# Edge loop written out, with three pairs of PSUM banks and TensorE's work done in pairs of chunks

**Trace summary.** How to read it: one execution, slowest core, us unless ns; L and a number is a source line. 1 busy time by engine, 2 the same in 40 slices (tenths; PEclk the granted TensorE clock), 3 DMA queues, 4 the chain that set the end, 5 groups by cost and what they waited for, 6 DMA issues and landing times. The chain is left out here.

```text
span 1008.0 us, 33754 instructions
## 1 busy us (share of the span) xinstructions
PE 913.9 (91%) x13132; PEld 543.3 (54%) x13132; DVE 827.0 (82%) x999; ACT 736.7 (73%) x900; POOL 139.1 (14%) x334
## 2 busy tenths in 40 slices
PE   1594988839999999999999999999999999998987
PEld 1573555515555555555555555555555555556965
DVE  4377799928999988999988999988999988994565
ACT  2354799727888888888888888888888888883035
POOL 1001000011212111212111212111222111210000
PEclk9998999959999999999999999999999999998989
DMA  3892011153344343344343344344344344332304
GB/s 79 187 244 72 3 45 45 45 135 96 108 119 115 95 125 98 104 118 116 95 122 100 95 123 118 96 115 109 94 117 125 96 110 113 94 95 72 97 22 146
DMA packets 89967, 103.35 MB, mean 103 GB/s; under 512 B 30016, under 2 KB 55872, under 8 KB 88768
## 3 DMA queue, kind: packets, MB, share of 16 engines
q1 hardware_dynamic: 87360, 98.48, 37.5%
q10 hardware_dynamic: 2304, 4.20, 1.2%
q0 software_dynamic: 256, 0.00, 0.0%
HBM read 73.29 MB, written 29.36 MB: 102 GB/s over the span
## 5 line engine op out<-in xcount | busy, mean ns | idle before, releaser
L812 DVE TENSOR_TENSOR big<-psum,rE 128x1024 f32<-128x1024 f32 x512 | 625.0, 1225 | 83.7 <-PE psum L749 79.4
L836 ACT ACTIVATE big<-big 128x1024 f32<-128x1024 f32 x512 | 537.0, 1063 | 123.8 <-DVE big L812 120.1
L749 PE MATMUL psum<-nodes,pick 114*128 114x512 f32 x1024 | 378.0, 451 | 19.3 <-DMA nodes<-x_d 18.6
L766 PE MATMUL psum<-big,wblk 128*32 128x128 f32 x8192 | 330.4, 279 | 0.6 <-ACT big L836 0.6
L766 PEld LDWEIGHTS psum<-big,wblk 128*32 128x32 f32 x8192 | 193.2, 109 | 164.3 <-issue 114.2
L749 PEld LDWEIGHTS psum<-nodes,pick 114*128 114x128 f32 x1024 | 153.8, 189 | 117.5 <-issue 101.9
L459 POOL TENSOR_TENSOR X<-Xf,X 128x512 fp32r<-128x512 f32 x32 | 41.2, 1288 | 486.0 <-ACT X L485 486.0
L721 POOL COPY wblk<-wE 32x64 f32 (+1 forms) x256 | 74.9, 293 | 176.7 <-PE psum L766 140.8
L470 PE MATMUL psum<-Wbg,x1s 128*64 128x128 f32 x256 | 55.8, 302 | 0.0
L468 PE MATMUL psum<-Wag,x1s 128*64 128x128 f32 x256 | 55.7, 302 | 0.0
L468 PEld LDWEIGHTS psum<-Wag,x1s 128*64 128x64 f32 x256 | 24.9, 137 | 46.5 <-issue 46.4
(11 more groups left out here) (144 smaller groups left out, 789.6 us busy)
## 6 DMA issues: line engine op xcount, KB each, us to landing
nodes<-x_d SPq DMA_DIRECT2D x64, 512.0 KB
x_d<-X SPq DMA_DIRECT2D x32, 512.0 KB, 2.7
nodes<-x_d SPq DMA_DIRECT2D x64, 256.0 KB
pick<-s_d SPq DMA_DIRECT2D x128, 64.0 KB
hT<-in_x SPq DMA_DIRECT2D x8, 512.0 KB, 5.2
adM_d<-big ACTq DMA_DIRECT2D x16, 256.0 KB, 3.7
s_d<-X SPq DMA_DIRECT2D x32, 128.0 KB, 2.6
big<-adM_d SPq DMA_DIRECT2D x16, 256.0 KB, 2.7
```

What stands on the lines that cost most here:

```text
L749: ins = pe.matmul(hbuf[c % 2][:, GB * D * j:GB * D * j + GB * D], pick[jh][0:R_END, P * t:P * t + P], nodes[jh][0:R_END, GB * D * tb:GB * ...
L766: ins = pe.matmul(psS[par][32 * a:32 * a + 32, D * hf:D * hf + D], wblk[:, blk:blk + 32], z[c % RING][:, GB * D * j + D * a:GB * D * j + D ...
L812: v.tensor_tensor(z[c % RING].rearrange("p (t g f) -> p t g f", g=GB, f=D), hbuf[c % 2].rearrange("p (t g f) -> p t g f", g=GB, f=D), r.un ...
L836: act.activation(z[c % RING], z[c % RING], ACT.Gelu).then_inc(g_ready, 1)
```

**Timings so far.**

| What | Value |
|---|---|
| median of 3 runs | 1007.1 us (1006.53 to 1007.25) |
| span of the profiled execution | 1008.0 us |
| busy PE, DVE, ACT, POOL | 913.9, 827.0, 736.7, 139.1 us |
| first and last scaling of the edge loop (line 812) begin | 219.9 and 912.0 us |
| 448 to 496 us of the span: busy PE, DVE, ACT | 47.94, 43.83, 40.91 us of 48 |
| granted TensorE clock in that stretch | 1.00 |

**Computes.**

```python
edge_feat = jnp.concatenate([ei, ej], axis=-1)          # (b, 64, 64, 256), every pair i, j
h = edge_feat @ We1 + be1
mu = jnp.mean(h, axis=-1, keepdims=True)
var = jnp.var(h, axis=-1, keepdims=True)
h = (h - mu) * jax.lax.rsqrt(var + LN_EPS) * ge + bge
h = jax.nn.gelu(h, approximate=False)
edge_out = h @ We2 + be2
messages = jnp.einsum('bij,bijd->bid', adjacency * (1.0 - jnp.eye(n)), edge_out)
node_input = jnp.concatenate([slots, messages], axis=-1)
delta = _mlp(node_input, Wn1, bn1, gn, bgn, Wn2, bn2)
return slots + delta
```

**Patch.** The loops over groups are written out on TensorE, VectorE and ScalarE. Gathered rows get three pairs of banks; the sums have one bank in place of two, and the operand of every group but the first shares the bank of the transposed sums, with waits for both. TensorE does two gathers, then two quarters of the operand (after chunks 1 and 3), then two weighings. ScalarE copies the sums of the group before after its Gelu of chunk 1, no longer of chunk 3, and the transposes come two chunks later.

```diff
@@ -59,8 +59,10 @@
 CK = JH * T // CT
 LAG = 4
 RING = 8
-OPERAND = {c: (c,) for c in range(GB)}
-TURN = 7
+HB = 3
+OWN = (0,) * 16
+OPERAND = {1: (0, 1), 3: (2, 3)}
+TURN = 9
 
 
 def constants():
@@ -443,7 +445,7 @@
                                  ).then_inc(s_out[k % 2], 16)
 
 
-        psX = bank[6]
+        psX = [bank[6], bank[7]]
         x1s_ready, x_psum, xf_ready, x_lo, x_out = map(sem, ("x1s_ready", "x_psum", "xf_ready", "x_lo", "x_out"))
 
         def copy_x(pool, g):
@@ -465,9 +467,9 @@
                 pe.wait_ge(x1s_ready, g + 1)
                 if not (isinstance(g, int) and g < 1):
                     pe.wait_ge(xf_ready, g)
-            pe.matmul(psX[0:N, D * a:D * a + D], x1s[:, N * a:N * a + N], wt["Wag"][:],
+            pe.matmul(psX[g > 0][0:N, D * a:D * a + D], x1s[:, N * a:N * a + N], wt["Wag"][:],
                       start=(a == 0), stop=True, skip_group_check=True)
-            ins = pe.matmul(psX[N:P, D * a:D * a + D], x1s[:, N * a:N * a + N], wt["Wbg"][:],
+            ins = pe.matmul(psX[g > 0][N:P, D * a:D * a + D], x1s[:, N * a:N * a + N], wt["Wbg"][:],
                             start=(a == 0), stop=True, skip_group_check=True)
             if a == GB - 1:
                 ins.then_inc(x_psum, 1)
@@ -480,9 +482,9 @@
                 act.wait_ge(s_out[par], 64 * (NC // 4))
             else:
                 act.wait_ge(x_out, g * 16 - 16)
-            act.copy(Xf[:], psX[:])
-
-            act.copy(Xhi[par], psX[:]).then_inc(xf_ready, 1)
+            act.copy(Xf[:], psX[g > 0][:])
+
+            act.copy(Xhi[par], psX[g > 0][:]).then_inc(xf_ready, 1)
 
         def store_x(sp, g, par):
 
@@ -658,8 +660,9 @@
 
         gsT = hT
         z = [big[:, CW * i:CW * i + CW] for i in range(RING)]
-        hbuf = [psum[:, CW * i:CW * i + CW] for i in range(2)]
-        psS, psT = bank[4:6], bank[7]
+        hbuf = [psum[:, CW * i:CW * i + CW] for i in range(HB)]
+        psS = bank[6]
+        psT = bank[7]
         op_in = [sem(f"op_in{i}") for i in range(JH)]
         w_blk, h_ready, z_ready, g_ready, sum_done, gs_ready, gsT_psum, gsT_ready = map(
             sem, ("w_blk", "h_ready", "z_ready", "g_ready", "sum_done", "gs_ready", "gsT_psum", "gsT_ready"))
@@ -741,112 +744,101 @@
                     if c % (CK // JH) == 0:
                         pe.wait_ge(op_in[jh], g * LOADS + LOADS)
                     k = g * CK + c
-                    if not (isinstance(k, int) and k < 2):
-                        pe.wait_ge(z_ready, k - 1)
+                    if k >= HB:
+                        pe.wait_ge(z_ready, k - HB + 1)
                     for j in range(CT):
                         t = t0 + j
                         tb = t // (T // TB)
-                        ins = pe.matmul(hbuf[c % 2][:, GB * D * j:GB * D * j + GB * D], pick[jh][0:R_END, P * t:P * t + P],
+                        ins = pe.matmul(hbuf[k % HB][:, GB * D * j:GB * D * j + GB * D], pick[jh][0:R_END, P * t:P * t + P],
                                         nodes[jh][0:R_END, GB * D * tb:GB * D * tb + GB * D], start=True, stop=True)
                     ins.then_inc(h_ready, 1)
 
-                def weigh(g, par, c):
-
+                def weigh(k):
+                    g, c = k // CK, k % CK
                     jh, t0 = chunk(c)
-                    pe.wait_ge(g_ready, g * CK + (c + 1))
+                    pe.wait_ge(g_ready, k + 1)
                     if c % (CK // JH) == 0:
                         pe.wait_ge(w_blk, g * (2 * Q) + Q * (jh + 1))
-                    if c == 0 and not (isinstance(g, int) and g < 2):
-                        pe.wait_ge(gs_ready, g - 1)
+                    if c == 0 and g >= 1:
+                        pe.wait_ge(gs_ready, g)
                     for j in range(CT):
                         t = t0 + j
                         hf = t // 8
                         for a in range(GB):
                             blk = ((jh * GB + a) * T + t) * 32
-                            ins = pe.matmul(psS[par][32 * a:32 * a + 32, D * hf:D * hf + D], wblk[:, blk:blk + 32],
-                                            z[c % RING][:, GB * D * j + D * a:GB * D * j + D * a + D],
+                            ins = pe.matmul(psS[32 * a:32 * a + 32, D * hf:D * hf + D], wblk[:, blk:blk + 32],
+                                            z[k % RING][:, GB * D * j + D * a:GB * D * j + D * a + D],
                                             start=(c == 0 and j == 0), stop=(jh == 1 and t % 8 == 7), skip_group_check=True)
                     ins.then_inc(sum_done, 1)
 
                 def turn(g):
-
                     pe.wait_ge(gs_ready, g + 1)
-                    if not (isinstance(g, int) and g < 1):
-                        pe.wait_ge(gsT_ready, g)
+                    if g + 2 < NG:
+                        pe.wait_ge(xf_ready, g + 3)
                     for hf in range(2):
                         ins = pe.transpose(psT[:, P * hf:P * hf + P], gs[:, D * hf:D * hf + D], ident)
                     ins.then_inc(gsT_psum, 1)
 
-                def group(g, par, first=False, last=False):
-                    for c in range(CK):
+                for g in range(NG):
+                    for c in range(0, CK, 2):
                         gather(g, c)
-                        if c in OPERAND and not last:
-                            for a in OPERAND[c]:
+                        gather(g, c + 1)
+                        if c + 1 in OPERAND and g + 1 < NG:
+                            if c == 0 and g >= 2:
+                                pe.wait_ge(gsT_ready, g - 1)
+                            for a in OPERAND[c + 1]:
                                 operand(pe, g + 1, a)
-                        if c >= LAG:
-                            weigh(g, par, c - LAG)
-                        elif not first:
-                            weigh(g - 1, 1 - par, c + CK - LAG)
-                        if c == TURN and not first:
+                        for k in (g * CK + c - LAG, g * CK + c + 1 - LAG):
+                            if k >= 0:
+                                weigh(k)
+                        if c + 1 == TURN and g >= 1:
                             turn(g - 1)
-
-                group(0, 0, first=True)
-                with pe.Fori(0, NG // 2 - 1) as i:
-                    group(i * 2 + 1, 1)
-                    group(i * 2 + 2, 0)
-                group(NG - 1, 1, last=True)
-                for c in range(CK - LAG, CK):
-                    weigh(NG - 1, 1, c)
+                for k in range(NG * CK - LAG, NG * CK):
+                    weigh(k)
                 turn(NG - 1)
 
             @block.vector
             def _(v):
-                def group(g, par, half):
-                    for c in range(CK):
-                        jh, t0 = chunk(c)
-                        k = g * CK + c
-                        v.wait_ge(h_ready, k + 1)
-                        if not (isinstance(k, int) and k < RING):
-                            v.wait_ge(sum_done, k - (RING - 1))
-                        r = rE[:, bass.ds(g * GE + GB * T * jh, GB * T)].rearrange("p (g t) -> p t g", t=T)[:, t0:t0 + CT, :]
-                        v.tensor_tensor(z[c % RING].rearrange("p (t g f) -> p t g f", g=GB, f=D),
-                                        hbuf[c % 2].rearrange("p (t g f) -> p t g f", g=GB, f=D),
-                                        r.unsqueeze(3).broadcast_to([P, CT, GB, D]), ALU.mult).then_inc(z_ready, 1)
-                steps(v, NG, group, 2, 0)
+                for k in range(NG * CK):
+                    g, c = k // CK, k % CK
+                    jh, t0 = chunk(c)
+                    v.wait_ge(h_ready, k + 1)
+                    if k >= RING:
+                        v.wait_ge(sum_done, k - (RING - 1))
+                    r = rE[:, g * GE + GB * T * jh:g * GE + GB * T * (jh + 1)].rearrange("p (g t) -> p t g", t=T)
+                    zk = z[k % RING].rearrange("p (t g f) -> p t g f", g=GB, f=D)
+                    hk = hbuf[k % HB].rearrange("p (t g f) -> p t g f", g=GB, f=D)
+                    n = CT - OWN[c]
+                    v.tensor_tensor(zk[:, 0:n], hk[:, 0:n],
+                                    r[:, t0:t0 + n, :].unsqueeze(3).broadcast_to([P, n, GB, D]), ALU.mult).then_inc(z_ready, 1)
 
             @block.scalar
             def _(act):
-                def sums(g, par):
+                def sums(g):
                     act.wait_ge(sum_done, g * CK + CK)
-                    if not (isinstance(g, int) and g < 1):
+                    if g >= 1:
                         act.wait_ge(gsT_psum, g)
-                    act.copy(gs[:], psS[par][:, 0:2 * D]).then_inc(gs_ready, 1)
+                    act.copy(gs[:], psS[:, 0:2 * D]).then_inc(gs_ready, 1)
 
                 def keep(g):
-
                     act.wait_ge(gsT_psum, g + 1)
                     for hf in range(2):
```

(27 more changed lines are left out.)

**Outcome.** Run time went up by 3.0%.

The kernel after takes 1034.3 us (median of 4 runs, 1033.15 to 1048.3) against 1007.2 us before: a ratio of 1.030 (95% interval 1.024 to 1.036). The forecast was 964 us, faster. In one experiment, that with the later copies, two of five executions lay over 1.5% above its fastest, in a slow state, and are left out of its time.

A forecast was written before the change was run, and what follows sets the result against it. The prediction took TensorE to bound the edge loop at 21.6 us a group, above DVE's 19.6. Fewer switches and a third bank pair, less ScalarE's delay, give 20.2 us: 31 groups save 1.4 each, 43 us, so 964 us, range 948 to 990.

The forecast's parts named there:

- the loads: Edge loop: loads for the next group, with a longer instruction stream, may give a few us of the 43 us saving back.
- the forecast's 20.2 us a group: Edge loop after the change: TensorE about 20.1 us, DVE's 19.6 closely reached, 0.1 to 0.3 us allowed for ScalarE.
- The clock: Edge loop: the prediction names no clock change and gives it no time.
- The switches: TensorE between gathers and weighings: half as many save up to 0.30 us a pair, estimated 0.18, 1.4 us a group.
- VectorE's floor: DVE's scaling in the edge loop: needs 1.225 us a chunk, 19.6 us a group, which TensorE could reach closely.
- ScalarE and the single bank of sums: ScalarE, busy 18.4 us a group, holds its sums copy until a late weighing: 0.1 to 0.3 us allowed.
- The strongest contrary case in the forecast: Edge loop: switches cost nothing, one sums bank makes ScalarE and TensorE wait 0.3 us a group: 1017 us; slower, chance 0.05.

**Why the forecast failed.**

**The main cause.** Each group's operand makes a round trip ahead of the next group: TensorE computes it in chunks 0 to 3, ScalarE copies it behind its Gelu of chunk 3, GpSimd splits it, it is stored to DRAM and loaded again. From the end of ScalarE's copies to the next group's first gather that takes 12.1 us on average, and the copies end 8.8 us after the group's first gather: together 20.95 us at full clock, however fast TensorE does the rest of the group. The change cut TensorE's own work from 21.4 to 18.5 us a group and this circle only from 21.65 (9.3 + 12.3) to 20.95 us. TensorE then stood 2.45 us at the start of each group, and with that its clock fell to the lower level in 20 of 29 groups, which took 22.2 to 24.4 us. The mean went from 21.7 to 22.4 us a group, and the kernel from 1007 to 1034 us. With ScalarE's copies moved from behind chunk 3 to behind chunk 1, ahead of its copy of the sums, and nothing else, the changed kernel took 914.9 us at 18.7 us a group: the wait at the first gathers was all but gone.

**The step that failed: the loads.** The forecast summed each engine's work for a group and gave the loads one clause, that they "may give a few back". They set the pace. The rows it rested on had a sign of it: the gathers of the kernel before waited for the load, 18.6 us in all, and though 15 us of that is the wait ahead of the first group, 13 of 29 later groups waited 0.15 to 0.5 us. Its own sum had a gap there too: 12 chunks of 1.23 us and 4 of 1.60 us are 21.2 us, and it put the whole measured group of 21.6 us down to TensorE. TensorE alone needs 21.44 us, which is what a group took with the loops written out alone, where no gather in the middle of the run waited; the last 0.2 us were the load's. Waits that small in about half of the turns say that two chains are nearly equally long, here TensorE's 21.4 us and the round trip, and that shortening one of them gives hardly anything beyond the other. Two runs on the kernel before show it from both sides: with the copies one chunk earlier it took 1003.2 us, 4 us less, because TensorE was there too; with the copies one chunk later 1053.9 us, 47 us more. In place of the forecast's 20.2 us a group the circle allowed 20.95 us at full clock, which is some 23 us of the 70 us by which the forecast missed.

**The clock: the larger part of the miss.** The forecast took the granted clock of 1.00 as given, a term at nothing. In the changed kernel a group at 1.00 took 20.8 us, one at 0.93 took 22.9 us and one at 0.85 took 24.4 us, with the stretch at the lower level (1.2 GHz in place of 2.4) next to the wait at its start. With 24 useless transposes in that wait the clock stayed at its upper level behind the first two groups and the kernel took 986.8 us, 47 us less. That agrees with 20 groups longer by 2.3 us each, and it is the reason why the result lay above 1007 us and not below it: the round trip alone, at full clock, would have given about 985 us (an estimate, 31 groups times the 0.7 us by which the circle got shorter). The clock fell because TensorE waited, so this follows from the step above, but its price was in no term. The Trainium skill, page "TensorE: Matmul & The Clock Gate", section "HAM oscillation — how this bites in real kernels", describes loads that TensorE waits for in every turn of a loop, each followed by work at the halved clock; these runs agree in kind, though here it followed in 20 of 29 turns and not in every one.

**The switches: right, and too small.** The forecast took 0.18 us a pair of chunks for going half as often between gathers and weighings, with 0.30 us as the most. It was 0.32 us: 2.15 us a pair against 2.47 us. With the operand's matmuls in pairs too, TensorE's own work fell by 2.9 us a group (21.4 to 18.5 us) where the forecast had 1.5 us. The gap that a timeline shows between two kinds of matmuls was a cost of the switch and not a wait: the 0.20 us ahead of a gather stand in the changed kernel too, right behind a long wait, when a bank is free. The Trainium skill, page "TensorEngine Tiling (Array Packing)", section "Key Properties", says that a change of tiling mode drains TensorE; the gathers use 128 columns of the array and the weighings 32, and the 0.32 us is in keeping with that, though no run here separates the drain from the rest of a switch.

**VectorE's floor: too high.** The forecast held VectorE to 1.225 us a chunk, 19.6 us a group, its mean duration. In the run with the earlier copies, with a stock of gathered chunks ahead of it, it did 16 of them in 18.19 us, 1.14 us each, while each record still says 1.2 us: the records overlap. In the kernel before its pace of 1.235 us was TensorE's. This floor limited no group of the changed kernel.

**ScalarE and the single bank of sums: part of it, unmeasured.** In the changed kernel ScalarE waits 1.4 us, in a group at the lower clock 2.9 us, for the last weighing before it can copy the sums, and its Gelus of chunks 2 and 3 and the operand's copies come behind that. The forecast allowed 0.1 to 0.3 us and saw it only as ScalarE's own time, not as a delay of the round trip. With the operand's copies put ahead of this wait they end 5.7 us after the first gather and not 8.8. Two banks for sums beside three pairs for gathered rows were not tried, so how much of the delay is the bank's stays open. The strongest contrary case in the forecast, 1017 us, had the side right and the mechanism wrong: it took the switches to cost nothing, and they cost 0.32 us a pair.

**The written-out loops** cost nothing: written out alone in the kernel before they gave 1003.5 us, a gain of 0.45%. Moving the load of the selection rows ahead of the operand's store in the queue didn't help either: 1060.9 us, since the store then landed 5.3 us after its issue (median) in place of 2.7 us.

**What to carry to other kernels.**

Ahead of shortening an engine's work in a loop, follow every value that one turn hands to the next, through DRAM too, and add up that circle: a wait of a few tenths of a microsecond that comes back in every second turn is a sign that the circle is as long as the engine's work. Start such a value's journey the moment it is ready; here two copies on ScalarE, moved by two chunks, turned a loss of 27 us into a gain of 92 us. And a new wait on TensorE is paid twice where its clock falls behind it: here the lower clock cost 47 us.

**What the runs showed of the hardware.**

- Going from gathers (two matmuls of 512 columns a chunk) to weighings (8 matmuls of 128 columns a chunk, each with 32 columns of weights) and back costs TensorE about 0.32 us, read from 2.47 us for two chunks with two such rounds and 2.15 us with one.
- VectorE's 128x1024 multiply out of PSUM has a record of 1.21 to 1.22 us and a spacing of 1.14 us when the next one is ready.
- In the changed kernel TensorE's clock fell to its lower level in 20 of 29 groups, with waits of 2.05 to 2.96 us at their start, and stayed up in 9 with waits of 1.7 to 3.0 us: the length of a wait alone doesn't say whether it falls. With waits of at most 0.5 us, in the kernel before, it never fell in those 29 groups.
- A 512 KB store landed 2.7 us after its issue (median) with 128 KB of broadcast selection rows issued behind it in the same queue, and 5.3 us after when they were issued ahead of it.
